# Softplus as one function of ScalarE, and a new order of work at the turn between two chunks

**Profile.** How to read it: one execution, slowest core, us unless ns; L and a number is a source line. 1 busy time by engine, 2 the same in 40 slices (tenths; PEclk the granted TensorE clock), 3 DMA queues, 4 the chain that set the end, 5 groups by cost and what they waited for, 6 DMA issues and landing times.

```text
span 760.7 us, 9795 instructions
## 1 busy us (share of the span) xinstructions
PE 587.6 (77%) x3058; PEld 340.2 (45%) x3058; DVE 610.5 (80%) x976; ACT 473.1 (62%) x725; POOL 582.7 (77%) x494
## 2 busy tenths in 40 slices
PE   2433555769987898779977998689878985998497
PEld 1212213426653464436644565257434653465255
DVE  6878577989888997989898988898898978895152
ACT  3377789787567856776777756886675464341321
POOL 0107899699978998889879996989889978997122
PEclk9665556999999999889997999899999997899699
DMA  8322324234532462336233643233324432431021
GB/s 320 155 83 92 124 93 166 84 92 149 172 128 67 142 221 89 90 130 206 84 105 93 206 144 115 88 124 117 105 90 142 138 105 83 139 122 40 0 84 48
DMA packets 43043, 90.80 MB, mean 119 GB/s; under 512 B 5584, under 2 KB 28496, under 8 KB 41840
## 3 DMA queue, kind: packets, MB, share of 16 engines
q1 hardware_dynamic: 42992, 90.18, 35.5%
HBM read 85.57 MB, written 3.54 MB: 117 GB/s over the span
## 4 chain that ended last, share of the span: by engine, by line
POOL 37%; PE 21%; issue 20%; DVE 10%; ACT 8%; DMA 2%; SPq 1%; POOLq 0%; DVEq 0%; ACTq 0%
POOL hc L1649 19%; POOL work L1668 7%; POOL ya L1657 5%; PE pf L550 5%; PE pf L794 3%; POOL xl L1628 3%; PE pg L550 3%; DVE hs L1304 2%; PE pg L679 2%; PE pf L726 2%; PE pf L711 2%; PE pf L724 2%; DVE stats L1219 1%; ACT xs L900 1%; DVE xc L1246 1%
## 5 line engine op out<-in xcount | busy, mean ns | idle before, releaser
L1304 DVE TENSOR_TENSOR_SCAN hs<-decay,pb 128x512 f32<-128x512 f32 x192 | 234.4, 1221 | 42.3 <-ACT decay L1025 12.9
L1649 POOL TENSOR_TENSOR hc<-hs,cg 128x512 f32<-128x512 f32 x168 | 217.7, 1297 | 29.7 <-DVE hs L1304 29.6
L1657 POOL TENSOR_TENSOR ya<-ya,hc 128x512 f32<-128x512 f32 x144 | 184.1, 1279 | 11.3
L794 PE MATMUL pf<-w,work 128*128 128x192 f32 x576 | 108.1, 331 | 11.4 <-POOL work L1668 11.2
L794 PEld LDWEIGHTS pf<-w,work 128*128 128x128 f32 x576 | 96.5, 191 | 24.9 <-POOL work L1668 16.6
L1668 POOL TENSOR_TENSOR work<-work,cwg 128x512 f32<-128x512 f32 x64 | 81.5, 1274 | 29.9 <-DMA cwg<-cw_home 18.4
L666 PE MATMUL pb<-bc,sel 96*128 96x512 bf16 x128 | 54.4, 427 | 60.0 <-DVE hs L1304 57.6
L1296 DVE TENSOR_TENSOR pb<-pb,ut 128x512 f32<-128x512 f32 x128 | 87.7, 685 | 8.3 <-PE pb L666 8.1
L1025 ACT ACTIVATE decay<-dt,a_neg 128x504 f32<-128x504 f32 x128 | 89.9, 705 | 4.3 <-DVE hs L1304 3.4
L550 PE MATMUL pf<-x_parts,w_hi 128*128 128x512 f16 x240 | 68.7, 397 | 3.9 <-ACT cvt L973 3.9
L1649 POOL TENSOR_TENSOR ya<-hs,cg 128x512 f32<-128x512 f32 x24 | 30.3, 1274 | 50.1 <-DVE hs L1304 37.0
(11 more groups left out here) (216 smaller groups left out, 1159.3 us busy)
## 6 DMA issues: line engine op xcount, KB each, us to landing
cg<-c_home SPq DMA_DIRECT2D x64, 512.0 KB, 3.6
cg<-c_home SPq DMA_DIRECT2D x128, 128.0 KB, 3.8
cwg<-cw_home SPq DMA_DIRECT2D x32, 512.0 KB, 4.1
xs<-in_x_dram SPq DMA_DIRECT2D x7, 1536.0 KB, 7.7
out_dram<-h SPq DMA_DIRECT2D x8, 384.0 KB, 2.6
work<-in_w_dram SPq DMA_DIRECT2D x2, 1152.0 KB, 11.9
xs<-in_x_dram SPq DMA_DIRECT2D x2, 768.0 KB, 6.4
w<-in_w_dram SPq DMA_DIRECT2D x1, 864.0 KB, 14.7
```

The source lines that it names most:

```text
L794: last = mm(tok_tile(2, tt), eh[k % EH_RING][:, tt * P:(tt + 1) * P], w2[:, e, :], start=False, stop=(k == EX - 1), skip_group_check=True)
L1304: v.tensor_tensor_scan(hs[u % H_RING], decay[u % A_RING], b[:], 0.0, ALU.mult, ALU.add).then_inc(s_h_ready, 1)
L1649: g.tensor_tensor(dst, hs[u % H_RING], cg[slot][:, j, :], ALU.mult).then_inc(s_hc_ready, 1)
L1657: g.tensor_tensor(ya[:, j, :], ya[:, j, :], hc[j], ALU.add).then_inc(s_y_added, 1)
```

**Timings so far.**

| what | value |
|---|---|
| median time | 763.68 us |
| time of the profiled execution | 762.57 us |
| span of its profile | 760.7 us |
| busy: PE, DVE, ACT, POOL | 587.6, 610.5, 473.1, 582.7 us |
| chain that ended last, largest shares | POOL 37%, PE 21%, issue 20%, DVE 10%, ACT 8% |
| stretch 299 to 380 us (a middle chunk): busy DVE, POOL, ACT | 72.12, 71.48, 58.15 us |
| ACT passes of softplus on 768 columns (Relu, Abs, Exp, Ln) | 831, 831, 830, 843 ns, x8 each |
| DVE `ut`<-`dt` times copied `xc`, L1286 | 954 ns, x8 |

**Task.**

```python
delta = jax.nn.softplus(jnp.einsum('bld,ed->ble', x_conv, delta_w) + delta_b)
def step(h, t_in):                       # over the sequence, 16 states for each of 192 channels
    dt, b_t, c_t, x_t = t_in
    A_bar = jnp.exp(dt[:, :, None] * A[None, :, :])
    h = A_bar * h + dt[:, :, None] * b_t[:, None, :] * x_t[:, :, None]
    y_t = jnp.sum(h * c_t[:, None, :], axis=-1)
    return (h, y_t)
```

**Modification.**

`delta_evac` writes Softplus straight from PSUM into `dt`, in slot 8; the Relu, Abs, Exp, Ln passes, the sum `steps` and the copy of `xc` go. `ut` is made in slot 11 (it was 22) from `xc` itself. The first norm's `norm_apply` (ACT) and `norm_low` (POOL) stand in slot 23 (they stood in 22), behind the next chunk's first decay. On TensorE `y_last` of the last chunk stands in front of `turn1`. Ahead of the first chunk `bc_high` comes before `delta_evac`, a one-element Softplus ahead of both, and `expert_scale` runs behind unit 2.

```diff
-              delta_evac=8, ... xc_copy=21, residual=3, finish=23, relu=18, abs=19,
-              exp=20, ln=20, norm_apply1=22)
+              delta_evac=8, ... residual=3, finish=23,
+              norm_apply1=23)
-              route_experts=9, bc_rest=9, route_weights=10, bc_parts=10, steps=22, embed_out=21, stats1=21,
-              step_inputs=22)
-POOL_AT = dict(inv_std2=4, norm_low2=5, with_out_b=9, inv_std1=21, norm_low1=22)
+              route_experts=9, bc_rest=9, route_weights=10, bc_parts=10, embed_out=21, stats1=21,
+              step_inputs=11)
+POOL_AT = dict(inv_std2=4, norm_low2=5, with_out_b=9, inv_std1=21, norm_low1=23)
...
-                turn(c, 0, [(s_ut_ready, c)])
+                turn(c, 0, [])
...
+                if post and slot == 0:
+                    y_last(i - 1)
                 if pre and slot == PE_AT["turn1"]:
                     turn1(i + 1)
-                if post and slot == 0:
-                    y_last(i - 1)
...
-            def delta_evac(c):
+            def delta_evac(c, par):
                 act.wait_ge(s_pd_done, c + 1)
-                wait(act, s_dt_ready, c)
+                wait(act, s_ut_ready, c - 1)
                 for part, (dst, src) in enumerate(((A, F[0]), (B, F[1][:, 0:HALF]))):
-                    last = f(sp_ln[:, dst], src, ACT.Identity, bias=col(cols, "delta_b", part),
+                    last = f(dt[par][:, dst], src, ACT.Softplus, bias=col(cols, "delta_b", part),
                              scale=xc_unscale[:, 0:1])
-                last.then_inc(s_pd_read, 1)
-
-            def softplus(c, step):
...
-            def xc_copy(c, par, home):
...
+                last.then_inc(s_dt_ready, 1)
...
             z_evac(0)
-            xc_copy(0, 0, zh)
-            delta_evac(0)
+            f(warm[:], neg_half[:, 0:1], ACT.Softplus)
             bc_high(0, 0)
-            softplus(0, "relu")
-            softplus(0, "abs")
+            delta_evac(0, 0)
             bc_middle(0, 0)
-            softplus(0, "exp")
-            softplus(0, "ln")
             f(warm[:], neg_half[:, 0:1], ACT.Exp)
...
-            def steps(c, par):
...
-            def step_inputs(c, par, xc_home):
+            def step_inputs(c, par):
                 dve.wait_ge(s_dt_ready, c + 1)
                 wait(dve, s_b_times_u, (c - 1) * NU)
-                dve.wait_ge(s_xc_copied, c + 1)
-                v.tensor_tensor(ut[par][:], dt[par][:], xc_home, ALU.mult).then_inc(s_ut_ready, 1)
+                dve.wait_ge(s_xc_ready, c + 1)
+                v.tensor_tensor(ut[par][:], dt[par][:], xc[par][:], ALU.mult).then_inc(s_ut_ready, 1)
...
             split_bc(0, 0, 0)
+            step_inputs(0, 0)
             split_bc(0, 0, 1)
-            expert_scale()
-            steps(0, 0)
-            step_inputs(0, 0, zh)
```

More of the change, by code:

```diff
@@ L79 @@
 ACT_AT = dict(copy1=0, x_evac=2, conv_tanh=3, scale_x=(9, 10), xc_high=4, z_evac=5, norm_apply2=5, copy2=7, gate_tanh=8, scores=9,
-              delta_evac=8, bc_high=8, bc_mid=10, cw_rows=11, lift_x=(11, 12), shift_x=(13, 14), xc_copy=21, residual=3, finish=23, relu=18, abs=19,
-              exp=20, ln=20, norm_apply1=22)
+              delta_evac=8, bc_high=8, bc_mid=10, cw_rows=11, lift_x=(11, 12), shift_x=(13, 14), residual=3, finish=23,
+              norm_apply1=23)
 DVE_AT = dict(mixer_out=1, conv=3, conv_gate=4, stats2=4, xc_low=5, z_gate=6, route_groups=9,
-              route_experts=9, bc_rest=9, route_weights=10, bc_parts=10, steps=22, embed_out=21, stats1=21,
-              step_inputs=22)
-POOL_AT = dict(inv_std2=4, norm_low2=5, with_out_b=9, inv_std1=21, norm_low1=22)
+              route_experts=9, bc_rest=9, route_weights=10, bc_parts=10, embed_out=21, stats1=21,
+              step_inputs=11)
+POOL_AT = dict(inv_std2=4, norm_low2=5, with_out_b=9, inv_std1=21, norm_low1=23)
 COLS = ["in_b_x", "in_b_z", "conv_w0", "conv_w1", "conv_w2", "conv_b", "delta_b", "D_param"]
@@ L162, in build @@
         zt = sb("zt", [P, PK])
-        sp_relu, sp_ln = zt, cvt
         xc = [sb(f"xc{i}", [P, PK]) for i in range(2)]
@@ L298, in build @@
         s_pbc_done = sem("pbc_done")
[L299 to L303, removed]
         s_dt_ready = sem("dt_ready")
         s_ut_ready = sem("ut_ready")
-        s_xc_copied = sem("xc_copied")
         s_bc_hi = sem("bc_hi")
@@ L583, in embed @@
                     else:
-                        wait(pe, s_pd_read, c)
+                        wait(pe, s_dt_ready, c)
                 for tt in (2 * half, 2 * half + 1):
@@ L764, in expert_up @@
                 elif pre:
-                    pe.wait_ge(s_pd_read, c + 3)
+                    pe.wait_ge(s_dt_ready, c + 3)
                 elif last_body:
-                    pe.wait_ge(s_ut_ready, c + 2)
+                    pe.wait_ge(s_dt_ready, c + 2)
+                    pe.wait_ge(s_eg_ready, c * EX)
                 if k == 0:
@@ L960, in conv_tanh @@
                 act.wait_ge(s_cv2_ready, (c + 1) * 2)
-                wait(act, s_dt_ready, c)
+                wait(act, s_xc_ready, c)
                 f(cvt[:], cv, ACT.Tanh).then_inc(s_cvt_ready, 1)
@@ L1071, in misc @@
                     x_evac(i + 1)
-                if pre and slot == ACT_AT["xc_copy"]:
-                    xc_copy(i + 1, 1 - par, cv)
                 if post and slot == ACT_AT["residual"]:
@@ L1092, in misc @@
                 if pre and slot == ACT_AT["delta_evac"]:
-                    delta_evac(i + 1)
+                    delta_evac(i + 1, 1 - par)
                 if pre and slot == ACT_AT["bc_high"]:
@@ L1109, in misc @@
                         shift_x(i + 2, half)
-                for step in ("relu", "abs", "exp", "ln"):
-                    if pre and slot == ACT_AT[step]:
-                        softplus(i + 1, step)
                 if i + 2 < n_chunks and slot == ACT_AT["norm_apply1"]:
@@ L1408, in misc @@
                         expert_mul(i - 1, k)
-                if pre and slot == DVE_AT["steps"]:
-                    steps(i + 1, 1 - par)
                 if pre and slot == DVE_AT["step_inputs"]:
-                    step_inputs(i + 1, 1 - par, cv)
+                    step_inputs(i + 1, 1 - par)
                 if i + 2 < n_chunks and slot == DVE_AT["embed_out"]:
@@ L1528, in body @@
                         gate_bias()
+                    if not post and u == 2:
+                        expert_scale()
             v.memset(round_col[:], ROUND)
```

**After the run.** Change in run time: +1.1%.

| | before | after |
|---|---|---|
| median time | 763.79 us (4 runs, 763.01 to 764.24) | 772.02 us (4 runs, 770.97 to 772.26) |
| span of the profiled execution | 760.7 us | 770.0 us |
| busy: PE, DVE, ACT, POOL | 587.6, 610.5, 473.1, 582.7 us | 593.8, 604.2, 445.6, 582.6 us |

The ratio is 1.0106, with a 95% interval of 1.0089 to 1.0124: the change makes the kernel 8.2 us slower, although ScalarE is busy 27.5 us less.

The account below looks back on a forecast made before the run. The prediction took GpSimd and VectorE, nearly always busy and waiting for each other, as the bound in middle chunks, with slack on ScalarE. It summed 763.7 - 15.4 + 12.6 - 2.5 = 758.3 us, range 749 to 766 us.

Parts of the forecast that it names:

- Ahead of the first chunk: Before the first scan: passes, a table load and a sum leave, about 5 us; expert scaling takes back 2.5: 2.5 us gained.
- the gain at the turn: Between chunks: GpSimd's waits for norm and last y sum get filled, convolution following; 2.2 us a turn, 15.4 over 7.
- The rival that the prediction named: Middle chunks lose both whole loads plus 0.3 us (17 us), turns give 1.0 us each (7 us): about 771 us; slower 0.17.
- The loads: Slot 8: two 1.28 us loads delay bc's middle part; VectorE waits about 1.8 us, passing through to GpSimd, per middle chunk.
- `ut` in slot 11: Slot 11 of six middle chunks: the product costs VectorE 0.95 us, of which 0.3 us counts.

**Why the prediction failed.**

The prediction said 758 us, faster, with a range of 749 to 766; measured were 772.02 us, against 763.79 before.

Some words first. A chunk of 512 tokens goes through in 24 units, and "units 10 to 12" is the time from the start of GpSimd's product with C for unit 10 to that for unit 12, as a mean of chunks 1 to 5 where no chunk is named. The turn is the stretch from unit 21 of one chunk to unit 5 of the next.

**The main cause.** Softplus is in another table than Exp, and the change put its two table loads of 1.28 us each into slot 8, where ScalarE's next work, the decay and the middle part of bc, is waited for. With Relu in the place of Softplus, which needs no load, and all else of the change in place, the kernel took 762.51 us, the time of the kernel before (ratio 0.9998). The same two loads put into the kernel before, with nothing else of the change, took it to 771.15 us (ratio 1.0113). The kernel before has two loads in a chunk as well, one before Ln and one behind it, but they fall into units 12 to 21, which take 33.1 us with and without loads: there GpSimd is busy for 32.4 of the 33.1 us. The number of loads in a chunk is the same; only their place changed. The prediction had priced this loss nearly right; what it set against it, the gain at the turn, did not come.

**The turn: the step that failed.** The prediction said 2.2 us gained at each turn, 15.4 us in all, "as the next chunk's convolution follows along"; measured were 3.1 us over the seven turns. GpSimd's waits did go, and from unit 21 to unit 0 the chunk got 3.2 us shorter. But the work behind did not follow: units 0 to 5 got 2.6 us longer, and 0.6 us stayed. With the old order of the turn put back into the kernel after, it took 771.0 us, the same as with the new one (772.02). What the next chunk waits for is not GpSimd's products but a path that starts with the statistics of the norm and goes on over transposes and copy to the projection. ScalarE makes the decay of unit 2 behind the copy, and the scan of that unit waited 0.86 us for it. A pass of 1.02 us added to that path made the kernel 13 us slower. At the turns into chunks 2 to 5, unit 5 starts 20.98 us after the norm, to 0.01 us, before and after the change and with the old order put back.

So the order gave nothing, and the 0.6 us come from the start of the norm: 2.9 us behind unit 21 instead of 3.5 (the same with the old order). At the turn at 293 us of the kernel before, GpSimd's first small step ahead of the norm took 0.92 us beside VectorE's sum of 1.08 us; with the sum gone it takes 0.20 us. At the turn into chunk 4 the sum came later: only the last of these steps was longer, 0.39 us instead of 0.20, and that turn gained just those 0.2 us. The sum alone was not taken out, so this is read from the rows and not tried.

With the norm shortened by 0.8 us nothing was gained (771.89 us), since the change had put the last y sum, 1.03 us of TensorE, in front of the transposes. With the norm shortened and the transposes in front of the y sum again the time fell to 766.67 us (ratio to before 1.0048, against 1.0115 with the shorter norm alone). The rival that the prediction named, that the work behind still waits for the norm, was right in its way, though the turn gave 0.6 and not 1.0 us and the loads cost less than it said. The prediction also counted seven turns alike, but no norm stands at the last one, and GpSimd waited 2.52 us for the y sum there before and after.

**The loads: right in mechanism and nearly in size.** The prediction said that VectorE would wait about 1.8 us for the middle part of bc (its own figures give 1.9) and that the wait would go through to GpSimd. VectorE waited 1.61 us for it and 0.35 us for the decay, and GpSimd's wait grew from 1.66 to 3.77 us. Together with VectorE's product `ut` in slot 11 it priced slots 8 to 11 at 2.1 us a chunk, 12.6 us in six chunks; units 10 to 12 grew by 2.4 us, from 6.8 to 9.2, and by 13.4 us in the six chunks. Of the 2.4 us the loads are 1.6, by the kernel with Relu.

**`ut` in slot 11: too small, and for a reason that I had not seen.** The prediction took 0.3 of its 0.95 us. With the loads gone, units 10 to 12 still take 7.6 us against 6.8 before, 0.8 us more. Most of it is GpSimd: its product of unit 11, which runs beside `ut`, takes 1.90 us, and 1.27 us elsewhere. The kernel before read the copy of `xc` from PSUM for `ut`; the change reads it from SBUF. The Trainium skill says in "SBUF — State Buffer", section "Who interferes with whom", that a `tensor_tensor` of VectorE with both inputs in SBUF contends with GpSimd's reads; these rows agree. The effect alone was not measured.

**Ahead of the first chunk: right.** The prediction took about 5 us from the way to the first scan and gave 2.5 us back for the scaling of the experts behind unit 2. The first scan starts 4.7 us sooner, the scaling makes GpSimd wait 3.09 us for the scan of unit 3, and at unit 21 of the first chunk 2.5 us are left.

**The end: left out.** Behind unit 5 of the last chunk the kernel after takes 2.1 us more. Of these, 1.7 us lie between the last two products: there TensorE's last expert product took 2.25 us for eight matmuls against 1.57, at a granted clock of 0.81 of full speed over the 9 us around it, where the kernel before had 1.00:

```profile
699.00:708.00 9.00, 8.39 (x27) 0.81 0.14 45
```

```profile
690.00:699.00 9.00, 6.99 (x29) 1.00 0.14 44
```

TensorE had stood still for 2.01 us in front of that product in both. The kernel with the shorter norm alone shows the same 0.81; with Relu, with the old order, with the loads in the kernel before and with the transposes first it is 1.00. Why the clock fell just there was not tried.

The sum as measured, by the spans: 2.5 us gained up to unit 21 of the first chunk, 3.1 gained at seven turns, 13.4 lost in units 10 to 12 of six chunks, 2.1 lost behind unit 5 of the last chunk, and 0.6 gained in all other units. That is the 9.3 us of the spans. The forecast had 2.5, 15.4, 12.6 and nothing for the rest (its own terms add up to 758.4, not 758.3 us): nearly all that it lacks is the turn.

**What to carry to other kernels.**

A cheaper instruction sequence can be dearer by its place: count the table loads that a function brings, and ask what waits for the engine's next result right behind them. Here two loads of 1.28 us that moved from a stretch with slack to one without cost more than 27.5 us less work of ScalarE gave back. A wait that goes away at a turn is worth only what the first thing behind it doesn't wait for by another path; follow the wait to that path (here statistics, norm, transposes, copy, projection) and see how much sooner the change starts it. Here that was 0.6 us. And when two paths end close together, shortening one can give nothing: 0.8 us off the norm gave nothing, and with the y sum out of its way too the kernel was 5 us faster, of which 3.6 us lie at the turns.

**What the runs showed of the hardware.**

- Softplus, Identity and Relu out of PSUM cost the same, 1.23 to 1.24 us for 512 and 256 columns together; each load took 1.28 us. The Trainium skill says so too, in "ScalarE activation tables: per-element evaluation and per-set limits", section "What a function is on this engine": with the same operands an instruction costs the same whichever table it reads, and functions of two sets are one load of 1283 ns apart.
- A VectorE product with both inputs in SBUF stretched a GpSimd product beside it from 1.27 to 1.90 us, and a VectorE sum with both inputs in SBUF stood beside a GpSimd step on 128x4 values that took 0.92 instead of 0.20 us.
- TensorE went on at the full clock of 2.4 GHz after standing still for 1.38 us in front of the projection (granted clock 1.00 in the 4 us from 305 us on). With one more pass of 1.02 us on ScalarE it stood still for 2.30 us, and at the turns into chunks 2 to 6 the granted clock behind that was 0.51 to 0.55, near the lower level of 1.2 GHz; at the turn into chunk 1 it stayed 1.00 after the same 2.30 us. Units 0 to 5 took 2.4 us more in the one case and 0.9 us more in the other.
